# One buffer in place of two for the output gate of an mLSTM layer, and its two halves multiplied at different places of a step

### What is the reference?

```python
# x: (8, 1024, 512); 8 heads, dqk 32, dv 64
x = x + 0.5 * ffn(layernorm(x), U1, V1, b1, U2, V2, b2)     # gelu(p @ V1 + b1), rank 128, 2048 wide
x = x + mlstm(layernorm(x), ...)
x = x + 0.5 * ffn(layernorm(x), U1, V1, b1, U2, V2, b2)

# mlstm
q, k, v, o_preact = x @ Wq.T, x @ Wk.T, x @ Wv.T, x @ Wog.T
...                                       # h: recurrence over the tokens of a sequence, by head
mu  = jnp.mean(h, axis=-1, keepdims=True)
var = jnp.mean((h - mu) ** 2, axis=-1, keepdims=True)
h_norm = (h - mu) * jax.lax.rsqrt(var + EPS) * ln_w + ln_b
y = (jax.nn.sigmoid(o_preact) * h_norm) @ Wout.T
```

### What does the change do?

The tile `og` has one half in place of two, 2 KB less for each partition. ScalarE's write of each half of the gate now waits for GpSimd's products of the half just before it, where it waited for those of the same half one step earlier. GpSimd does the products of half 0 for step `n + 1` between the two `h_rstd_of` of step `n`, and only those of half 1 at the end of the step. The number and size of the operations stay.

```diff
-        og = sb("og", [P, 2, D])
+        og = sb("og", [P, D])
...
-                nc.gpsimd.tensor_tensor(ogw[:, c], og[:, c], weights["ln_w"][:, :], ALU.mult).then_inc(S["ogw_done"], 1)
-                nc.gpsimd.tensor_tensor(ogb[:, c], og[:, c], weights["ln_b"][:, :], ALU.mult).then_inc(S["ogw_done"], 1)
+                nc.gpsimd.tensor_tensor(ogw[:, c], og[:, :], weights["ln_w"][:, :], ALU.mult).then_inc(S["ogw_done"], 1)
+                nc.gpsimd.tensor_tensor(ogb[:, c], og[:, :], weights["ln_b"][:, :], ALU.mult).then_inc(S["ogw_done"], 1)
...
                 spread(n, 0)
                 h_rstd_of(n, 0)
+                if ahead:
+                    out_gate(n + 1, 0)
                 h_rstd_of(n, 1)
                 spread(n, 1)
                 if ahead:
-                    for c in range(2):
-                        out_gate(n + 1, c)
+                    out_gate(n + 1, 1)
...
-            def og_evac(n, c, first=False):
+            def og_evac(n, c):
 
                 act.wait_ge(S["og_mm"], n.count(2, c + 1))
-                if not first:
-                    act.wait_ge(S["ogw_done"], (n + -1).count(4, 2 * c + 2))
-                nc.scalar.activation(og[:, c], og_bank[c][:, :], ACT.Tanh, scale=0.5).then_inc(S["og_tanh_done"], 1)
+                act.wait_ge(S["ogw_done"], n.count(4, 2 * c))
+                nc.scalar.activation(og[:, :], og_bank[c][:, :], ACT.Tanh, scale=0.5).then_inc(S["og_tanh_done"], 1)
 
             def og_finish(n, c):
                 act.wait_ge(S["og_tanh_done"], n.count(2, c + 1))
-                nc.scalar.activation(og[:, c], og[:, c], ACT.Copy, scale=0.5, bias=0.5).then_inc(S["og_done"], 1)
+                nc.scalar.activation(og[:, :], og[:, :], ACT.Copy, scale=0.5, bias=0.5).then_inc(S["og_done"], 1)
```

More of the change, by code:

```diff
@@ L858, in front @@
                 e_cols(n)
-                og_evac(n, 0, first=True)
+                og_evac(n, 0)
                 og_finish(n, 0)
@@ L862, in front @@
                 turn(n + 1)
-                og_evac(n, 1, first=True)
+                og_evac(n, 1)
                 og_finish(n, 1)
```

### What did one profiled run look like?

One profiled execution on the slowest core, in us unless ns is written; L12 is line 12 of the kernel. 1 busy time (PEld: TensorE's weight loads), 2 busy tenths in 40 slices (PEclk: granted clock), 3 DMA queues, 4 the chain that ended last, 5 costly groups with the idle time before them and its releaser, 6 DMA issues. The chain is left out here.

```text
span 2093.7 us, 37206 instructions
## 1 busy us (share of the span) xinstructions
PE 2041.4 (98%) x12096; PEld 1739.2 (83%) x12096; DVE 1603.7 (77%) x3161; ACT 1219.6 (58%) x2411; POOL 569.0 (27%) x657
## 2 busy tenths in 40 slices
PE   6999999998999999999999999999997999999999
PEld 5888888886889888888888888898885888888887
DVE  6777777775888787888878787888876777777775
ACT  5877777784444444343444444344434787778776
POOL 3221222211232323233332323233233122122211
PEclk9999999999999999999999999999997999999999
DMA  4211222125565555656455555646553121122111
GB/s 160 96 61 60 80 80 78 42 91 151 153 172 164 161 175 152 184 152 171 149 167 175 157 175 155 180 146 170 158 159 106 61 81 60 60 80 80 60 40 61
DMA packets 102590, 254.60 MB, mean 122 GB/s; under 512 B 10416, under 2 KB 19136, under 8 KB 90640
## 3 DMA queue, kind: packets, MB, share of 16 engines
q1 hardware_dynamic: 97040, 244.16, 37.7%
q10 hardware_dynamic: 5328, 9.52, 1.5%
q0 software_dynamic: 176, 0.34, 0.0%
HBM read 169.83 MB, written 84.15 MB: 121 GB/s over the span
## 5 line engine op out<-in xcount | busy, mean ns | idle before, releaser
L403 DVE TENSOR_TENSOR ffn_h_lo<-ffn_hb,ffn_h_hi 128x512 fp32r<-128x512 f32 x512 | 353.2, 690 | 149.8 <-ACT ffn_h_hi L323 143.7
L319 ACT ACTIVATE ffn_hb<-ffn_hb,w_b 128x512 f32<-128x512 f32 x512 | 338.7, 662 | 84.8 <-PE ffn_hb L439 69.4
L323 ACT ACTIVATE ffn_h_hi<-ffn_hb 128x512 fp32r<-128x512 f32 x512 | 307.0, 600 | 16.2
L837 ACT ACTIVATE cell_wt<-cell_wt,cell_cols 128x128 f32<-128x128 f32 x512 | 159.6, 392 | 114.9 <-DVE cell_wt L1003 114.9
L747 POOL TENSOR_TENSOR cell_state_bd<-cell_state,w_head_mask 128x260 f32<-128x260 f32 x128 | 77.9, 630 | 301.0 <-DVE cell_state L1042 267.8
L1183 PE MATMUL cell_wb<-vo_hi,cell_xt_hi 128*128 128x512 f32 x384 | 158.1, 412 | 0.8 <-ACT cell_og L817 0.7
L1185 PE MATMUL cell_wb<-vo_lo,cell_xt_hi 128*128 128x512 f32 x384 | 151.2, 394 | 0.0
L1184 PE MATMUL cell_wb<-vo_hi,cell_xt_lo 128*128 128x512 f32 x384 | 150.6, 392 | 0.0
L282 POOL TENSOR_TENSOR ffn_xb<-x_first,w_b_half 128x512 f32<-128x512 f32 x64 | 86.1, 1377 | 234.7 <-DVE out_buffer L370 224.6
L282 POOL TENSOR_TENSOR ffn_xb<-ffn_x_odd,w_b_half 128x512 f32<-128x512 f32 x64 | 87.3, 1397 | 225.0 <-DVE out_buffer L370 225.0
L1299 PEld LDWEIGHTS cell_n_b<-cell_v,cell_a 128*128 128x128 f32 x1024 | 137.9, 196 | 9.9 <-DVE cell_a L1010 1.9
(11 more groups left out here) (194 smaller groups left out, 5901.9 us busy)
## 6 DMA issues: line engine op xcount, KB each, us to landing
cell_d_wide<-cell_d_scratch SPq DMA_DIRECT2D x32, 1024.0 KB, 5.2
cell_k_stack<-cell_k_scratch SPq DMA_DIRECT2D x96, 256.0 KB, 6.1
cell_q_stack<-cell_q_scratch SPq DMA_DIRECT2D x96, 256.0 KB, 8.3
x_after_ffn<-out_buffer SPq DMA_DIRECT2D x16, 1024.0 KB, 3.9
x_first<-x_after_ffn SPq DMA_DIRECT2D x32, 512.0 KB, 9.4
out_buffer<-x_after_ffn SPq DMA_DIRECT2D x32, 512.0 KB, 4.1
cell_q_scratch<-cell_q_parts SPq DMA_DIRECT2D x32, 512.0 KB, 2.8
cell_k_scratch<-cell_k_parts SPq DMA_DIRECT2D x32, 512.0 KB, 2.8
```

The costliest lines, as they stand in the source:

```text
L319: nc.scalar.activation(bank[:, :], bank[:, :], ACT.Gelu_apprx_tanh, bias=b1[:, j:j + 1]).then_inc(gelu_done, 1)
L323: nc.scalar.activation(h_hi[:, j % RING], bank[:, :], ACT.Copy).then_inc(h_hi_done, 1)
L403: nc.vector.tensor_tensor(h_lo[:, j % RING], h_bank[j % RING][:, :], as_f32(h_hi[:, j % RING]), ALU.subtract)\
L837: last = nc.scalar.activation(wt[:, g, j, c], wt[:, g, j, c], ACT.Exp, bias=cols[:, n.parity, c, r:r + 1])
```

### How long did it take before?

| | before |
|---|---|
| median of 3 runs | 2095.48 us |
| lowest, highest | 2095.48, 2098.92 us |
| time of the profiled execution | 2095.48 us |
| its span | 2093.7 us |
| mean granted TensorE clock | 0.990 |
| TensorE matmul (PE) busy | 2041.4 us, 98% |
| VectorE (DVE) busy | 1603.7 us, 77% |
| ScalarE (ACT) busy | 1219.6 us, 58% |
| GpSimd (POOL) busy | 569.0 us, 27% |

### What was expected?

TensorE was taken to bound the kernel where the change acts, with the middle steps unchanged and only the last step gaining: 2095.5 - 1.5 = 2094.0 us, range 2091.5 to 2098.0 us.

### What happened to the run time?

The edit cost 0.64% of the run time.

| | before | changed |
|---|---|---|
| median us | 2097.2 (4 runs, 2095.48 to 2100.93) | 2111.2 (4 runs, 2109.41 to 2112.74) |
| ratio to before | | 1.0064, 95% interval 1.0046 to 1.0082 |
| time of the profiled execution | 2095.48 | 2107.77 |
| its span | 2093.7 | 2106.0 |
| mean granted TensorE clock | 0.990 | 0.991 |

The account below looks back on a forecast made before the run.

Parts of the forecast that it names:

- TensorE bounds the kernel in these steps: From 600 to 1500 us, matmuls are busy 900 of 900 us, so gains of GpSimd, ScalarE or VectorE cannot show.
- The new waits of ScalarE and GpSimd: Around 1018.8 to 1025.1 us: the gate's second eviction has 3.7 us spare, GpSimd's variance of half 1 has 1.9 us.
- The middle steps should keep their length: In the middle steps neither added wait becomes real, so their length was to stay unchanged.
- The slow side: Moved products stretch VectorE's state update and normalisation; 1 us over in 31 steps: 2126 us, 0.2 us: 2102; slower chance 0.07.
- At the last step 1.5 us come back: Near 1568 us, mask additions shorten; up to 2.1 of TensorE's 3.5 us wait return, counted as 1.5 us.

### Why was the prediction wrong?

The main cause: the products of gate half 0 that GpSimd now makes in the middle of a step stand beside a VectorE addition of 8 elements for each partition, `den + CELL_EPS`, and hold it until they end. It takes 0.85 to 1.16 us instead of 0.17 in 30 of 31 steps (0.70 us in one). The addition (`den` is the denominator of `h`) is a link of VectorE's chain from the numerator over `h` and its statistics to `hot_lo`, what is left of the gated and transposed `h` after rounding, which the output projection on TensorE needs. With only the products moved, on two buffers, the kernel took 2110.8 us, as the whole change did (2111.2); with the whole change and this one addition given an input in PSUM it took 2094.5 us, against 2096.3 us for the kernel before beside it.

Point by point:

- *TensorE bounds the kernel in these steps, so nothing gained elsewhere shows.* Right, but it was read one way only. An engine without idle time hides gains of the others; it does not hide losses. 900 of 900 us busy says that `hot_lo` came in time, not by how much.
- *The new waits of ScalarE and GpSimd have 3.7 and 1.9 us to spare.* Right that neither costs anything. In the step at 1025 us of the changed kernel the products end at 1028.90 us, the gate's second eviction starts 3.5 us later and GpSimd's next work 2.6 us later, which by then waits for VectorE. The eviction starts 7.06 us after the start of the write of `ho` (the gated `h`) in place of 7.04.
- *The middle steps should keep their length.* This is the step that failed. Over 24 steps in the middle, the mean length of a step went from 33.53 to 34.01 us. The prediction priced the two waits that the diff writes down and gave no term to what VectorE does beside the moved products. `hot_lo` had some 0.7 us to spare: in the kernel before it ended at 1023.10 us and the projection started at 1023.83. Steps with a held addition alone lose 0.93 us on VectorE (median) and start the projection 0.24 us late; every second step also has the multiplication of the state by its keep flag held (1.00 us for 0.29), so that `hot_lo` is on average 1.17 us late and the projection 0.49. A further 0.10 us for each step lies in the first matmul after the gap, 0.50 us for 0.40. Together (0.24 + 0.49) / 2 + 0.10 = 0.47 us a step, and 0.47 x 31 = 14.6 us. From the first to the last matmul of line 1246, one of the first and one of the last step, the trace shows 1058.9 us for 1045.1, 13.8 more.
- *The slow side: the moved products stretch VectorE's work by 0.2 to 1 us a step beyond the spare time, 2102 to 2126 us.* The mechanism was the right one and its band held the result, but it was given 7 in 100. It was called a stretching of the state update and the normalisation in general. In the trace the large operations of that stretch kept their lengths (state update 0.48 us for two, the scaled `h` 0.69, its statistics 0.69); one that was never looked at, too small for the page, took the loss.
- *At the last step 1.5 us come back.* Right in place: the two mask additions took 2.35 us for 4.52, and TensorE's wait behind them 2.0 us for 3.5. That the wait fell by the very 1.5 us is in part luck, for the prediction took 0.6 us off its 2.1 without a row that gives them. It also read the trace too widely: of the four products only those of half 1 ran beside the mask additions; those of half 0 had ended at 1568.18 us, 0.47 us before, and had only pushed the others there. With the held addition freed, the changed kernel is faster than before by 0.12% (0.02 to 0.21), about 2.5 us, and TensorE's wait at that place is 1.6 us there; the interval holds the forecast 1.5 us but is too wide to prove it. In the change as it was, the 14 us of the middle swamped it.

To be short does not free a VectorE operation; its form and the place of its inputs made the difference. Beside GpSimd's product, which has both inputs and its output in SBUF, an addition from SBUF to SBUF was held, and so was one with two inputs in SBUF (up to 1.14 us); with one input in SBUF and one in PSUM it took 0.161 to 0.165 us in all 64 places. To have input and output in SBUF is not enough to be held. In the changed kernel with the addition freed, the reciprocal of `den` behind it, 8 elements from SBUF to SBUF, ran inside the span of a product in 30 steps and took 0.20 us each time. In the changed kernel the turning of the keep flag, a `tensor_scalar` of one element, ran inside one in 15 steps and took 0.15 us; why it was not held stays open. One step of each, the first with the addition freed:

```profile
1021.69 1.27 POOL L736 TENSOR_TENSOR cell_ogb<-cell_og,w_ln_b 128x512 f32<-128x512 f32 x1
1021.86 0.16 DVE L1025 SCALAR_TENSOR_TENSOR cell_den<-cell_den,cell_n_b 128x8 f32<-128x8 f32 x1
1022.06 0.20 DVE L1027 RECIPROCAL cell_rden<-cell_den 128x8 f32<-128x8 f32 x1
```

```profile
1060.39 1.39 POOL L735 TENSOR_TENSOR cell_ogw<-cell_og,w_ln_w 128x512 f32<-128x512 f32 x1 [1.00 <-DVE cell_ho L1069]
1060.68 0.15 DVE L1049 TENSOR_SCALAR cell_keep_c<-cell_keep_c 128x1 f32<-128x1 f32 x1
```

The Trainium skill, SBUF — State Buffer, section "Who interferes with whom", says that VectorE and GpSimd share a pair of SBUF ports as a lock for a whole instruction: `tensor_scalar` in a two-port mode takes it, two SBUF inputs contend with a GpSimd instruction that reads SBUF, and an operation with at most one SBUF input outside those modes does not contend. What was held and what was not agrees with these three kinds, if the held additions ran in such a mode and the one-element operation did not, which no run here shows. That the ports are the place where it happens is the page's statement; the runs show only which forms are held and until when.

### What carries over to other kernels?

When work moves on GpSimd, lay its new place over VectorE's timeline and look, among the smallest too, for VectorE operations with two inputs in SBUF and for those with a scalar (`tensor_scalar`) from SBUF to SBUF. Not every one of them is held, so look at its length in the trace: where it is held, its price is what is left of GpSimd's operation, not its own length. Then ask how much the chain behind it has to spare; a full TensorE row doesn't tell, the start of the matmul less the end of its last input does. Here one input from PSUM was enough to free such an operation, without moving anything.

### What did the runs show of the hardware?

A held operation of 8 elements lasts until GpSimd's operation ends. In the changed kernel the 8-element addition ended 0.02 to 0.03 us after the recorded end of GpSimd's product, whether it had begun 0.2 us or 0.4 us after the product began (1.14 and 0.88 us long). Between two products back to back VectorE got its turn: the multiplication of the state by its keep flag at 1060.86 us ran for 1.00 us, to 1061.86, 0.08 us past the recorded end of the first product and 1.2 us before that of the second. The next row is the addition, held until the second one's end.

```profile
1060.86 1.00 DVE L1051 TENSOR_SCALAR cell_state<-cell_state,cell_keep_c 128x130 f32<-128x130 f32 x1
...
1062.18 0.88 DVE L1025 TENSOR_SCALAR cell_den<-cell_den 128x8 f32<-128x8 f32 x1
...
1060.39 1.39 POOL L735 TENSOR_TENSOR cell_ogw<-cell_og,w_ln_w 128x512 f32<-128x512 f32 x1 [1.00 <-DVE cell_ho L1069]
1061.74 1.29 POOL L736 TENSOR_TENSOR cell_ogb<-cell_og,w_ln_b 128x512 f32<-128x512 f32 x1
```

It holds in the other direction too: in the kernel before, 31 of GpSimd's products began while VectorE's line 999 ran (two inputs in SBUF), and took 1.74 to 1.76 us in place of 1.28; one began beside a mask addition (two inputs in SBUF as well) and took 2.24 us.
